# Column vectors loaded early, row vectors late, stream 0's first split on VectorE, denser warming products, and a new order in a graph-transformer kernel

## The edit

Stream 0's first split gets its own operations: VectorE applies gain and shift straight from PSUM (`T_wide`) and subtracts the rounded part (`T_low`), where ScalarE (`T_full`) and GpSimd (`T_rest`) did it. The other streams keep the old way. The durations that the scheduler assumes for transfers are altered. Up to 45 us of the scheduled time a gap of TensorE of over 300 ns (before: 600) gets warming products, one per 160 ns of gap (before: 320), and in the first gap one per 230 ns (before: 430). `bias` waits for the previous one, as both write a buffer of a ring of two. All priorities are new, so the whole static order is; among it `load_rows` and `load_cols` have other places in the queue of transfers.

```diff
+FIRST = (0, "0")
-MOVED = {"load": 1050, "load_adj": 500, "load_cols": 250, "load_rows": 5500, "w_load": 1050}
+MOVED = {"load": 1500, "load_adj": 420, "load_cols": 250, "load_rows": 6000, "w_load": 780}
+MOVED_FIRST = {("load", 0): 1050, ("w_load", JOB["k0"]): 1600, ("w_load", JOB["q0"]): 1600}
-SHORT_GAP = 600
-FIRST_FILLER, FILLER = 430, 320
+SHORT_GAP, EARLY_GAP, EARLY = 600, 300, 45000
+FIRST_FILLER, FILLER, EARLY_FILLER = 230, 320, 160
...
-EARLIER = {'A': -49381, 'O': 7989, 'O_out': -266919, 'P': 194898, 'P1': -450906, 'P1_out': -59670, 'P_hi': -14398, 'P_lo': 223379, 'S': 278358, 'S1':
+EARLIER = {'A': 7679, 'O': 21526, 'O_out': -63684, 'P': 92855, 'P_hi': 87255, 'P_lo': 2081, 'S': 763103, 'S1': -15000, 'T': -19244, 'T_full': 52227,
...
+    if name == "T" and (s, l) == FIRST:
+        return ("T_wide", s, l, i)
...
         t = op("T", s, l, 0, *deps)
+        if (s, l) == FIRST:
+            wide = op("T_wide", s, l, 0, t, ("load_cols", 0, 0, 0))
+            return op("T_low", s, l, 0, op("T_hi", s, l, 0, wide))
...
-            if gap > SHORT_GAP and (op[0] != "y" or op[3] == 0):
-                fillers[op] = int(gap / (FIRST_FILLER if free == WARM else FILLER))
+            early = start[op] < EARLY
+            if gap > (EARLY_GAP if early else SHORT_GAP) and (op[0] != "y" or op[3] == 0):
+                fillers[op] = int(gap / (FIRST_FILLER if free == WARM else EARLY_FILLER if early else FILLER))
...
                     dve.wait_ge(*adj_in[s].at(("load_adj", s, 0, 0)))
+                    if first_of[name, l] != op:
+
+                        dve.wait_ge(bias_ready.sem, bias_ready.count[op] - 1)
...
+                elif name == "T_wide":
+                    u = ("T", s, l, 0)
+                    filled_by(u)
+                    dve.wait_ge(cols_in.sem, 16)
+                    for c in range(C):
+                        last = V.tensor_scalar(full(s)[:, c], halves(u)[:, c], cols[GAIN[l]][:, c:c + 1], cols[SHIFT[l]][:, c:c + 1], ALU.mult, ALU.add)
+                    taken_by(u, last)
+                elif name == "T_low":
+                    dve.wait_ge(*hi_taken.at(("T_hi", s, l, 0)))
+                    V.tensor_tensor(xT[s][:, 1], full(s), xT[s][:, 0].bitcast(F32), ALU.subtract).then_inc(low_ready.sem, 1)
```

More of the change, by code:

```diff
@@ L95 @@
             "q_lo": (786, 868), "v_rest": (602, 680), "mask": (953, 1090), "P_lo": (598, 677), "O_out": (534, 612), "o_add": (790, 870),
-            "y_add": (609, 692), "mask1": (457, 595), "p_inv": (264, 345), "rescale": (792, 870), "w_lo": (600, 682)},
+            "y_add": (609, 692), "mask1": (457, 595), "p_inv": (264, 345), "rescale": (792, 870), "w_lo": (600, 682), "T_wide": (650, 740), "T_low": (600, 680)},
     "POOL": {"consts": (850, 980), "rstd": (790, 740), "affine": (2580, 2640), "add_row": (1230, 1290),
@@ L131 @@
-EARLIER_IN = {(0, '0'): 135999, (0, '0a'): 272483, (0, '0m'): 56670, (0, '3a'): -105078, (0, 'mid'): 87998, (0, 0): 349288, (0, 1): -10488, (0, 2):
[6 rows of a table removed]
-EARLIER_AT = {('A', 1): 26026, ('A', 2): -876460, ('A', 4): 19840, ('O', 3): -141901, ('O_out', 0): -314494, ('O_out', 3): -26088, ('P', 0): 178303, ('P',
[3 rows of a table removed]
[L142 to L166, removed]
@@ new lines @@
+EARLIER = {'A': 7679, 'O': 21526, 'O_out': -63684, 'P': 92855, 'P_hi': 87255, 'P_lo': 2081, 'S': 763103, 'S1': -15000, 'T': -19244, 'T_full': 52227,
+    'T_hi': -33279, 'T_lo': 47472, 'T_low': -24129, 'T_rest': 784581, 'T_wide': -13307, 'add_row': 41804, 'affine': 2105, 'apply': 277029,
+    'bias': -675478, 'consts': -6415, 'edges': 366371, 'exp': -5509, 'exp1': 64153, 'gelu': 43209, 'h': 172570, 'h_hi': 4123, 'h_lo': -17459,
+    'k': 43614, 'k_hi': -119546, 'load': 88779, 'load_adj': -4938, 'load_cols': 21560, 'load_rows': -316442, 'mask': -37296, 'mask1': 33507,
+    'norm': -20630, 'o': -156212, 'o_add': -137068, 'p_inv': -172278, 'q': -848, 'q_hi': -258484, 'q_lo': -24477, 'qk': -594042, 'qk_out': 6777,
+    'rescale': -1219, 'rstd': 46795, 'stats': 26444, 'store': -13996, 'u': -43297, 'u_out': -211434, 'v': -87692, 'v_hi': -3003, 'v_low': 1081,
+    'v_mid': -22501, 'v_rest': -316359, 'w_hi': 4477, 'w_lo': -39192, 'w_load': -95056, 'w_mm': -2112520, 'y': 98750, 'y_add': -69999}
@@ new lines @@
+EARLIER_IN = {(0, '0'): -4154, (0, '0a'): -410620, (0, '0m'): 154433, (0, '3a'): -64753, (0, 'mid'): 212281, (0, 0): 326998, (0, 1): 124504, (0, 2):
[6 rows of a table added]
+EARLIER_AT = {('A', 1): -40892, ('A', 2): 18285, ('A', 4): 90698, ('O', 0): -10806, ('O', 3): 141320, ('O_out', 0): 93493, ('O_out', 3): 22130, ('P', 0):
+    166117, ('P', 3): 1708, ('P1', 1): -5123, ('P1', 2): 94538, ('P1', 4): -38636, ('P1_out', 1): 125168, ('P1_out', 2): -37640, ('P1_out', 4):
+    29762, ('P_hi', 0): -140295, ('P_hi', 3): -42389, ('P_lo', 0): -7399, ('P_lo', 3): -195445, ('S', 0): -540759, ('S', 3): -120476, ('S1', 1):
+    -29171, ('S1', 2): 51188, ('S1', 4): -73760, ('T', '0'): -379338, ('T', '0a'): -104080, ('T', '0m'): -1121, ('T', '3a'): -30641, ('T', 1):
+    -21590, ('T', 2): -3324, ('T', 3): -12921, ('T', 4): 15962, ('T_full', '0'): -1706, ('T_full', '0a'): 73154, ('T_full', '0m'): -21943,
+    ('T_full', '3a'): -40224, ('T_full', 3): -190449, ('T_full', 4): -20963, ('T_hi', '0'): 80267, ('T_hi', '0a'): -16173, ('T_hi', '0m'):
+    36752, ('T_hi', '3a'): 16197, ('T_hi', 1): 106909, ('T_hi', 3): -57659, ('T_hi', 4): 20574, ('T_lo', 1): -62673, ('T_lo', 2): 42776,
+    ('T_lo', 4): 12379, ('T_low', '0'): 9164, ('T_rest', '0'): 41762, ('T_rest', '0a'): -4518, ('T_rest', '0m'): 218675, ('T_rest', '3a'): 1750,
+    ('T_rest', 3): 4276, ('T_wide', '0'): 120060, ('add_row', '0'): -71463, ('add_row', 'mid'): -4557, ('add_row', 3): -526, ('add_row', 4):
+    -4671, ('affine', 3): 16777, ('apply', '0'): -15364, ('apply', 'mid'): -25746, ('apply', 3): -25449, ('bias', 0): -3272, ('edges', 0):
+    -1439997, ('exp', 3): 4169, ('exp1', 2): -20833, ('exp1', 4): -100505, ('gelu', 0): 38229, ('h', 0): -872507, ('h_hi', 0): -610933, ('h_lo',
+    0): 6250, ('k', 0): 53678, ('k', 3): -145221, ('k_hi', 0): -15952, ('k_hi', 3): -9599, ('k_lo', 0): 33451, ('k_lo', 3): 55701, ('load', 0):
+    42934, ('load_cols', 0): 16980, ('load_rows', 0): 12850, ('mask', 0): -7988, ('mask', 3): -124195, ('mask1', 1): 3081, ('mask1', 2): 43364,
+    ('mask1', 4): 60777, ('norm', 0): 77272, ('norm', 3): 23269, ('o', 0): -81422, ('o', 3): -63385, ('o_add', 0): 33952, ('o_add', 1): -7374,
+    ('o_add', 2): -2861, ('o_add', 3): -135371, ('o_add', 4): -40724, ('p_inv', 1): -150501, ('p_inv', 2): -228023, ('p_inv', 4): 178235, ('q',
+    0): 290710, ('q', 3): -18667, ('q_hi', 0): -47042, ('q_hi', 3): -68935, ('q_lo', 3): 17541, ('qk', 1): 114809, ('qk', 2): -920438, ('qk',
+    4): -15216, ('qk_out', 1): -181880, ('qk_out', 2): -46394, ('qk_out', 4): -216815, ('rescale', 1): -39684, ('rescale', 2): -309291,
+    ('rescale', 4): 345741, ('rstd', '0'): -125619, ('rstd', 'mid'): -15046, ('rstd', 1): 14887, ('rstd', 2): -31073, ('rstd', 3): 31315,
+    ('rstd', 4): 132332, ('stats', 'mid'): 2932, ('stats', 1): 68608, ('stats', 2): -34285, ('stats', 3): 61478, ('stats', 4): -24969, ('store',
+    4): -91339, ('u', 1): 32879, ('u', 2): 1531, ('u', 4): 42445, ('u_out', 1): 64156, ('u_out', 2): 188578, ('u_out', 4): -2602, ('v', 0): 864,
+    ('v', 3): -934046, ('v_hi', 0): -1137531, ('v_hi', 3): 167, ('v_mid', 0): -17737, ('v_mid', 3): 425618, ('v_rest', 0): -789, ('v_rest', 3):
+    -97994, ('w_hi', 0): 95952, ('w_hi', 1): 39135, ('w_hi', 10): 7665, ('w_hi', 11): 13797, ('w_hi', 12): 4615, ('w_hi', 13): 20166, ('w_hi',
+    14): 116937, ('w_hi', 17): 130151, ('w_hi', 2): -139520, ('w_hi', 3): -3239, ('w_hi', 4): 428, ('w_hi', 5): -11641, ('w_hi', 6): 49192,
+    ('w_hi', 7): -5808, ('w_hi', 8): 2339, ('w_hi', 9): 66783, ('w_lo', 16): -41177, ('w_lo', 17): 6116, ('w_lo_pool', 0): -22273, ('w_lo_pool',
+    1): 27741, ('w_lo_pool', 10): -111726, ('w_lo_pool', 11): 18555, ('w_lo_pool', 12): -15305, ('w_lo_pool', 13): 79446, ('w_lo_pool', 14):
+    129571, ('w_lo_pool', 15): 73909, ('w_lo_pool', 2): -3320, ('w_lo_pool', 3): 56581, ('w_lo_pool', 4): -58629, ('w_lo_pool', 5): 86584,
+    ('w_lo_pool', 6): -167647, ('w_lo_pool', 7): 105156, ('w_lo_pool', 8): -245268, ('w_lo_pool', 9): 11631, ('w_load', 0): -8198, ('w_load',
+    1): 52649, ('w_load', 10): -58578, ('w_load', 11): 45130, ('w_load', 12): -16522, ('w_load', 13): 138801, ('w_load', 14): 7358, ('w_load',
+    15): -3228, ('w_load', 16): -15628, ('w_load', 17): -15392, ('w_load', 2): 110544, ('w_load', 3): 76650, ('w_load', 4): -127536, ('w_load',
+    5): -23662, ('w_load', 6): 11657, ('w_load', 7): 81463, ('w_load', 8): 11347, ('w_load', 9): 171564, ('w_mm', 16): -89996, ('w_mm', 17):
+    27599, ('y', 0): 1231, ('y_add', 0): -110723}
@@ L305, in step @@
     name, s, l, _ = op
-    moved = MOVED.get(name, 0)
+    moved = MOVED_FIRST.get((name, s), MOVED.get(name, 0))
     if name in ("w_load", "w_hi", "w_lo_pool") and JOBS[s][3] == DK:
```

(4 more changed lines are left out.)

## The computation

```python
# layer 0: pre-norm, 8 heads, MLP of 1024
nx = ln(x, ln1_g, ln1_b)
q, k, v = nx @ wq + bq, nx @ wk + bk, nx @ wv + bv
scores = q k^T / sqrt(32) + where(adj > 0, 0.1 * adj * adj, -inf)
x1 = x + softmax(scores) v @ wo + bo
x = x1 + gelu(ln(x1, ln2_g, ln2_b) @ w1 + b1) @ w2 + b2
# layer 1, twice: one head of 128
q, k = x @ Wq.T + bq, x @ Wk.T + bk
x = ln(x + softmax(masked q k^T / sqrt(128)) x @ Wc.T) * g + b
# layer 2: 8 heads, post-norm;  layer 3: one head of 256, post-norm
x = ln(x + mha(x) @ Wo + bo) * gamma + beta
x = ln(x + softmax(masked (x Wq)(x Wk)^T / 16) (x Wv) @ Wo + bo) * gamma + beta
```

## Where the time went without the edit

| | |
|---|---|
| median of 3 runs | 260.68 us |
| profiled execution, own time / span of its slowest core | 262.64 / 260.8 us |
| spans of the cores | 257.5 to 260.8 us |
| TensorE busy / mean granted clock of that core | 232.2 us (89%) / 0.967 |
| VectorE, ScalarE, GpSimd busy | 202.9, 178.0, 139.8 us |
| chain that ended last | VectorE 44%, TensorE 35%, ScalarE 8% |
| DMA | 10.89 MB; 0 to 20 us at over 90% of 16 engines, later little |

### One profiled run, no edit

The page is one execution under the profiler, slowest core; times in us unless marked ns, Lnnn a source line. Parts: engine busy times, 40 slices in busy tenths (PEclk is TensorE's granted clock), DMA queues, the critical chain, the costliest instruction groups (busy, mean ns, idle before and its releaser), DMA issues.

```text
span 260.8 us, 6260 instructions; the slowest of 8 cores (257.5 to 260.8 us)
## 1 busy us (share of the span) xinstructions
PE 232.2 (89%) x2248; PEld 220.7 (85%) x2248; DVE 202.9 (78%) x730; ACT 178.0 (68%) x451; POOL 139.8 (54%) x131
## 2 busy tenths in 40 slices
PE   6499598998899997999999899999999898996980
PEld 5499486997899997999999899998889797996870
DVE  2769979999996564191339359999999999897955
ACT  2446958989999594953796476788855889734430
POOL 3578338396758999681037303241166883566511
PEclk9859959999999999999999999999999999999997
DMA  7994005003110221210000000000000000001021
GB/s 152 255 259 144 1 3 153 11 19 85 26 38 3 89 72 44 84 40 3 0 0 3 0 4 0 4 0 3 0 4 3 0 4 0 4 0 40 3 80 40
DMA packets 10653, 10.89 MB, mean 42 GB/s; under 512 B 768, under 2 KB 10496, under 8 KB 10496
## 3 DMA queue, kind: packets, MB, share of 16 engines
q1 hardware_dynamic: 10624, 10.50, 14.5%
HBM read 9.45 MB, written 1.05 MB: 40 GB/s over the span
## 4 chain that ended last, share of the span: by engine, by line
DVE 44%; PE 35%; ACT 8%; issue 6%; DMA 2%; POOL 2%; SPq 1%; POOLq 0%; DVEq 0%; ACTq 0%
PE bank L710 8%; PE bank L712 8%; PE bank L711 8%; DVE bank L1026 7%; DVE stats L1059 4%; DVE xn L1071 4%; ACT e L960 4%; DVE p L1022 3%; PE bank L777 3%; DVE x L1131 3%; DVE x L1083 3%; DVE xn L1077 3%; DMA cols_all<-in_columns 2%; DVE neg_max L1026 2%; DVE xn L1118 2%
## 5 line engine op out<-in xcount | busy, mean ns | idle before, releaser
L1026 DVE CUSTOM_DVE_ANT_0 bank<-bank,bias 128x128 f32<-128x128 f32 x152 | 38.9, 322 | 6.5 <-PE bank L872 6.3
L960 ACT ACTIVATE e<-bank,neg_max 128x128 f32<-128x128 f32 x128 | 35.3, 415 | 6.4 <-DVE neg_max L1026 6.4
L691 POOL TENSOR_TENSOR xT<-xn,xT 128x512 fp32r<-128x512 f32 x20 | 26.1, 1310 | 18.7 <-ACT xT L925 15.6
L667 POOL TENSOR_TENSOR rstd<-var_eps,minus_half 128x2 f32<-128x2 f32 x24 | 18.9, 790 | 29.8 <-DVE var_eps L1065 29.3
L701 POOL TENSOR_TENSOR hT<-h,hT 128x512 fp32r<-128x512 f32 x16 | 20.6, 1300 | 18.7 <-ACT hT L981 18.7
L685 POOL TENSOR_TENSOR x<-x,rows_all 128x512 f32<-128x512 f32 x16 | 20.7, 1302 | 14.1 <-PE bank L777 11.4
L752 PE MATMUL bank<-ident 128*128 128x128 f32 x144 | 22.2, 306 | 4.9 <-DVE p L1022 2.3
L937 ACT ACTIVATE xn<-bank,cols_all 128x256 f32<-128x256 f32 x32 | 15.2, 549 | 14.9 <-PE bank L777 11.6
L752 PEld LDWEIGHTS bank<-ident 128*128 128x128 f32 x144 | 20.3, 219 | 5.3 <-DVE p L1022 2.6
L710 PE MATMUL bank<-xT,w_w 128*128 128x256 f32 x80 | 24.0, 299 | 0.0
L810 PE MATMUL bank<-ident,e 128*128 128x128 f32 x128 | 20.1, 281 | 3.8 <-ACT e L960 3.7
(11 more groups left out here) (122 smaller groups left out, 871.7 us busy)
## 6 DMA issues: line engine op xcount, KB each, us to landing
stage<-in_L_gnn_w SPq DMA_DIRECT2D x8, 256.0 KB, 4.9
rows_all<-in_rows SPq DMA_DIRECT2D x1, 1536.0 KB, 11.5
x<-in_x SPq DMA_DIRECT2D x4, 256.0 KB, 6.1
out<-x SPq DMA_DIRECT2D x4, 256.0 KB, 2.2
adj<-in_adj SPq DMA_DIRECT2D x4, 128.0 KB, 7.4
stage<-in_L_gnn_WcT SPq DMA_DIRECT2D x2, 256.0 KB, 2.9
stage<-in_L_gnn_Wo SPq DMA_DIRECT2D x2, 256.0 KB, 3.0
stage<-in_L_gnn_wq SPq DMA_DIRECT2D x1, 256.0 KB, 4.1
```

Source lines behind the costliest of these rows:

```text
L691: nc.gpsimd.tensor_tensor(xT[s][:, 1], full(s), xT[s][:, 0].bitcast(F32), ALU.subtract).then_inc(rest_ready.sem, 1)
L960: last = activation(e[:, item(s, l, i) % E_RING, g, :], by_block(u)[:, g], ACT.Exp, scale=-1.0, bias=neg_max[turn(s, l)][:, b, n:n + 1])
L1026: return V.tensor_tensor_reduce(out=scores, in0=scores, in1=mask, op0=ALU.add, op1=ALU.min, scale=-scale, scalar=GREATEST, accum_out=neg)
```

## A guess before measuring

VectorE was taken to limit 40 to 60 us, fed by stream 0's start. Gains of 3, 2.3 and perhaps 1.5 us summed to up to 6.8; 4 us was taken, giving 256.7 us (253.3 to 260.3, 8 chances in 10).

## Timing with the edit

The kernel now needs 7.7% more time.

The changed kernel takes 281.22 us (281.04 to 288.48, 4 runs) beside 260.71 us (260.18 to 260.74, 4 runs) of the kernel before: ratio 1.077, 95% interval 1.072 to 1.082, 20.5 us slower. The ratios leave out executions in which some cores ran at a lower clock than the others. Its profiled execution took 281.18 us, with a span of 279.4 us.

A forecast was written before the change was run, and what follows sets the result against it.

The forecast's parts named there:

- The sum: Whole kernel: 3 us from an earlier first projection, 2.3 us from its full clock, perhaps 1.5 us at 34 to 36 us; up to 6.8 us.
- the new order at about 1.5 us either way: After 60 us only the new order counts; its effect could not be sized, about 1.5 us faster or slower.
- denser warming: Warming products on TensorE: denser ones may now stand in front of real work; no separate size given.
- some 5 us from the start: Stream 0's first projection: some 3 us sooner, and 2.3 us more from its 24 products at full clock.
- The column vectors were to come early: Start: ScalarE's scaled copy idled 3.28 us until the column vectors landed; loading them early was to remove that wait.
- The copy and subtraction on VectorE: Stream 0's first split, after transposes end at 6.99 us: about 0.7 and 0.65 us, estimated from 512-element VectorE work.
- The projection was to start at about 9.2 us: Stream 0's first projection on TensorE: at about 9.2 instead of 12.31 us, some 3 us sooner, if wk is landed and split.
- a way to slower: Late wk or adjacency, fillers ahead of ready work and a worse-packed middle end at 262.5 us; slower by over 0.2%: 0.13.
- The clock at the start: Projections at 12.3 to 17.5 us: full clock saves 2.3 us; a second half-clock stretch, 34 to 36 us, perhaps 1.5 us.
- VectorE is the limit and the start passes through: VectorE, busy 19.73 of 20 us from 40 to 60 us, profits only if adjacency, biases and scores arrive earlier too.

## Review

### Why the prediction was wrong

The forecast was 256.7 us (253.3 to 260.3); the kernel took 281.2. The sum failed in three terms. It put nothing for a lower clock that the new order could bring on, which cost about 12 us. It put the new order at about 1.5 us either way and gave denser warming no price of its own; the two cost some 7 us. And it expected some 5 us from the start, which came out about 1 us behind.

The cores of the changed kernel show the split. Those that stayed at full clock (6 of 32 core executions) took 266.6 us in the median, those with one stretch at a clock of 0.81 took 278.8, and the cores of the kernel before about 258. So the lower clock costs about 12 us and all else 8 to 9, of which about 1 at the start.

- **The main cause, the clock.** In the new order a block of two projections of real data and 48 score products runs without a pause on all cores (on the slowest from 36.9 to 41.5 us), and 160 us at a granted clock of 0.81 follow (41.8 to 201.9 us). With 18 warming products (36 in the trace) put between these operations and the next projection no core fell in 32 core executions, and the kernel took 272.9 us instead of 281.2. That is less than 12 us back, as the added products themselves take about 4 us of TensorE. With 36 products of real data put around the same scores in the old order, 20 of 48 core executions fell to 0.81; these took 281.2 us in the median and the others 265.2. Without these products, and with the same new warming, none of 32 fell. Load alone is not the cause: in the kernel before, all eight cores ran the MLP at a clock of 1.00 with TensorE busy for 19.2 to 19.7 of 20 us.

  The page "TensorE: Matmul & The Clock Gate" of the Trainium skill (section "Seeing it yourself") describes a peak-current limit that takes the whole die to 13/16 of the clock once three of its cores run dense matmuls. The level agrees: 13/16 is 0.8125, here 0.81. Its extent does not: the page has the whole die fall, here pairs of cores fell while the other pair of the die stayed at full clock. Nor does its condition, as the MLP at 1.00 shows. The page has the limit hold while the load lasts; here every traced stretch ended after about 160 us, in the midst of other work. That the block works through current is therefore an inference from the level.

  That the block brings the fall on is shown. It does so often and not always, and the kernel before fell too, in 4 of 168 core executions beside the experiments. Whether all cores have to run it at once was not tried, nor whether an idle pause would do what the products of the identity did.
- **The rest, order and warming.** The prediction held the new order for a term that could not be sized, "about 1.5 us either way". From stream 0's scores to the end the eight cores of the kernel before took 239.9 us in the median. With the new loads and the VectorE split, but the old order and warming, they took 240.5. With the old order and the new warming they took 242.2. With the new order they took 249.7 where warming products were added around stream 1's scores, and 250.8 with the old warming (the six cores that did not fall, which were at half clock for 17 to 21 us of it, beside 0 to 7 in the kernel before). Both figures hold something besides the order, so the 10 to 11 us more are not its cost alone. In the change itself the estimate is 7 us for order and warming together (266.6 less 19.8 to the first scores, beside 239.9). The loss lies between stream 0's scores and the first product of w2. This stage took 58.2 us before, with VectorE busy 96% of it; in the new order, with the added warming and at full clock, it took 67.8 us for the same VectorE work. The new order puts projections ahead of the scores that VectorE waits for, and later leaves TensorE with warming products and 16 transposes (44 to 53 us) and VectorE dry (53 to 56 us). Moving stream 1's scores 3 us forward gave back at most 1 us, so which of the many changed places count is open.
- **The start, step by step.** The column vectors were to come early. They kept their place, the fifth transfer, issued at 2.73 us (2.75 before). They still landed sooner, 4.5 us after issue on the slowest core instead of 6.4, and nothing waited for them. But x of stream 0 moved from first to second, behind a weight, and VectorE took four operations on the adjacency ahead of the normalised x, which was ready at 8.2 us instead of 6.3. The copy and subtraction on VectorE were sized at 0.7 and 0.65 us and took 1.00 and 0.68. The projection was to start at about 9.2 us and started at 15.04. Warming products held TensorE twice: 54 (counted in the trace) kept the transposes back until 10.4 us where their operand was ready at 8.2, and 38 kept the projection back until 15.0 where its operand was ready at 13.7. With the old warming in the changed kernel the first projection began at 12.4 us in the median of the cores, with the new at 14.1, and in the kernel before at 12.1. The prediction named such warming as a way to slower, and gave it too little weight.
- **The clock at the start.** This mechanism was right: no half-clock stretch is left between 8 and 41 us, and the 24 first projection products take 0.12 us each instead of 0.21. But it comes at a price: the new warming alone, in the old order, made the kernel 4.2 us slower (265.2 us) at a mean clock of 0.99. There the warming cost more than the clock gave back.
- **VectorE is the limit and the start passes through.** Right in direction. With the old order and the new loads, stream 0's scores came 4.0 us later, and the kernel took 267.2 us, 6.6 us more than the kernel before beside it. That a gain at the start would have arrived as well is likely, but no run had one.
- **What no term covered.** The sum knew two clocks, full and half, and counted more TensorE activity as a gain in clock alone. The third level stands in no row of the kernel before's profiled execution.

### What to carry to other kernels

More TensorE activity is not always better: look at the granted clock over the whole span, on all cores, after each change of order, and read a level between half and full as a cost of its own. Where it appears, look at what TensorE did just ahead of it, and put a few products of the identity between those operations before anything else is judged. A warming product belongs only where the operand is surely not ready. In a fixed order, read when the operand was ready and when the last warming product ended; the difference is what the warming costs. A newly derived order is the largest part of a change: compare it by stages, with the busy share of the engine that sets each stage.

### What the runs showed of the hardware that was not expected

- A granted clock of 0.81 that begins abruptly and in every trace kept lasts about 160 us: 159.8 to 160.5 us on the eight cores of the changed kernel, 158.8 on two cores of the kernel before with real products around the scores, and from 40.9 and 41.1 to 201.1 and 201.3 us on two cores of the changed kernel with the old warming. There it ended at the same distance, although the clock was at half (0.50) for 7 us of it. It can last longer, or come again: in four executions, of three of the kernels, pairs of cores had a mean clock of 0.80 to 0.84 over spans of 283 to 292 us, where one stretch gives 0.86 to 0.89. No trace of these was kept.
- It takes cores in pairs, 0 and 1 or 2 and 3, and can leave the other pair of the die alone (269.4 and 277.9 us for cores 1 and 2 of one execution).
- Which products run matters, and not only how busy TensorE is. With 18 more products of the identity (36 in the trace) between the projections and scores, and TensorE busy 100% from 38 to 46 us, the clock stayed at 1.00, while 36 of real data brought it down on 20 of 48 cores. The two kinds differ in shape and data, and these runs do not tell which of the two counts. Eight cores in the MLP of the kernel before, TensorE busy for 19.2 to 19.7 of 20 us, stayed at 1.00.
- The kernel before has it too, seldom: in 2 of its 21 executions beside the experiments two cores were at a mean clock of 0.88, and the kernel took 271.4 and 271.6 us instead of 260 to 263.
